# A two-layer feature-interaction kernel: 29 coefficient tiles in the order low, inner, high instead of 30 in the order high, low, inner

**Trace summary.** How to read it: one execution, slowest core, us unless ns; L and a number is a source line. 1 busy time by engine, 2 the same in 40 slices (tenths; PEclk the granted TensorE clock), 3 DMA queues, 4 the chain that set the end, 5 groups by cost and what they waited for, 6 DMA issues and landing times.

```text
span 93.5 us, 3106 instructions
## 1 busy us (share of the span) xinstructions
PE 89.8 (96%) x1292; PEld 86.2 (92%) x1292; DVE 74.2 (79%) x184; ACT 66.0 (71%) x135; POOL 29.1 (31%) x61
## 2 busy tenths in 40 slices
PE   5999999999999999999999999999999999999980
PEld 5999999999999999999999999999988889888870
DVE  1698959999999999999999999100779959999220
ACT  3207679999999476679867667668999769696030
POOL 7100000000593999508999200000039600000000
PEclk9999999999999999999999999999999999999999
DMA  1999998844000002707996970000006786440011
GB/s 37 285 242 357 400 368 212 233 117 124 11 0 0 0 7 44 172 12 163 177 238 59 156 158 12 7 0 7 0 0 130 136 185 98 73 135 3 0 56 56
DMA packets 6128, 10.45 MB, mean 112 GB/s; under 512 B 1754, under 2 KB 4322, under 8 KB 5996
## 3 DMA queue, kind: packets, MB, share of 16 engines
q1 hardware_dynamic: 4466, 7.90, 30.1%
q0 software_dynamic: 1184, 1.91, 12.5%
q10 hardware_dynamic: 464, 0.44, 1.9%
HBM read 6.76 MB, written 0.52 MB: 78 GB/s over the span
## 4 chain that ended last, share of the span: by engine, by line
PE 96%; DVE 1%; issue 0%; DVEq 0%
PE ps L592 48%; PE ps L676 13%; PE ps L679 7%; PE ps L578 5%; PE ps L626 5%; PE ps L627 4%; PE ps L628 4%; PE ps L642 4%; PE ps L657 3%; PE ps L685 1%; PE ps L684 1%; PE ps L683 1%; DVE res L559 0%; DVE still L460 0%; DVEq L558 0%
## 5 line engine op out<-in xcount | busy, mean ns | idle before, releaser
L592 PEld LDWEIGHTS ps<-x_diag,prods 64*92 64x92 f32 (+1 forms) x1024 | 45.1, 163 | 0.6 <-issue 0.6
L592 PE MATMUL ps<-x_diag,prods 64*92 64x54 f32 (+1 forms) x1024 | 45.4, 246 | 0.0
L711 ACT ACTIVATE moments<-ps 105x432 f32<-105x432 f32 (+1 forms) x64 | 30.8, 525 | 16.4 <-PE ps L592 16.4
L568 DVE TENSOR_TENSOR value<-moments,value 128x768 fp32r<-128x768 f32 (+1 forms) x20 | 15.9, 848 | 8.9 <-ACT value L752 8.9
L676 PE MATMUL ps<-value,coef_hi 128*128 128x512 f32 x52 | 18.5, 399 | 0.0
L752 ACT ACTIVATE value<-moments 128x768 fp32r<-128x768 f32 (+1 forms) x20 | 14.1, 757 | 1.6 <-PE ps L679 0.7
L321 POOL DMA_DIRECT2D inner<-moments x15 | 8.6, 580 | 17.2 <-ACT moments L711 17.2
L456 DVE TENSOR_TENSOR prods<-x_ring 128x672 f32<-128x672 f32 (+1 forms) x17 | 13.8, 812 | 0.0
L449 DVE TENSOR_TENSOR prods<-x_ring 128x448 f32<-128x448 f32 (+1 forms) x17 | 10.1, 593 | 2.4 <-DMA x_ring<-x_ext 2.4
L676 PEld LDWEIGHTS ps<-value,coef_hi 128*128 128x128 f32 x52 | 9.7, 187 | 2.2
L727 ACT ACTIVATE d<-ps 128x352 f32<-128x352 f32 x26 | 10.3, 496 | 0.1
(11 more groups left out here) (66 smaller groups left out, 107.9 us busy)
## 6 DMA issues: line engine op xcount, KB each, us to landing
x_ring<-x_ext SPq DMA_DIRECT2D x7, 288.0 KB, 4.2
x_diag<-x_cols SPq DMA_DIRECT2D x24, 54.0 KB, 2.6
w_raw<-w_t SPq DMA_DIRECT2D x1, 896.0 KB, 10.0
w_raw<-w_t SPq DMA_DIRECT2D x1, 768.0 KB, 6.8
inner<-moments POOLq DMA_DIRECT2D x6, 117.0 KB, 7.0
out_t<-res SPq DMA_DIRECT2D x4, 128.0 KB, 2.2
u_raw<-w_t SPq DMA_DIRECT2D x1, 384.0 KB, 7.2
moments<-moments POOLq DMA_DIRECT2D x1, 364.0 KB, 6.8
```

What stands on the lines that cost most here:

```text
L568: nc.vector.tensor_tensor(place[:, :, 1, :], values(c, u0, u1), place[:, :, 0, :].bitcast(F32), ALU.subtract).then_inc(value_lo_ready, 1)
L592: last = nc.tensor.matmul(bank(n + r)[0:out_rows, i * WIDTH:(i + 1) * WIDTH], prods[t % SLOTS_OF_PRODS][rows, g, columns], x_diag[t % DIAG ...
L711: nc.scalar.activation(moments[t // 4][0:rows, MC * half:MC * (half + 1), b0:b0 + NB_BANK], bank(n)[0:rows, 0:PER_BANK * WIDTH].rearrange( ...
```

**Starting point.**

| | before |
|---|---|
| time, median of 3 (lowest, highest) | 95.77 us (95.67, 97.93) |
| the profiled execution: time, span | 95.29 us, 93.5 us |
| granted TensorE clock, mean | 1.0 of full speed |
| busy share of the span: PE, DVE, ACT, POOL | 96%, 79%, 71%, 31% |
| chain of waits that ended last, by engine | PE 96%, DVE 1% |
| the same by line | L592 (moments) 48%, L676 13%, L679 7%, L642 (transposes) 4%, L657 3%, L683 to L685 1% each |
| DMA share of engines, 74 to 76 us and 76 to 78 us | 0.93, 0.70 |

**Reference program.**

```python
def _cin_layer(x_prev, x0, W, b):
    return jnp.einsum('bik,bjk,hij->bhk', x_prev, x0, W) + b[None, :, None]
x1 = _cin_layer(inputs, inputs, W1, b1)      # inputs (512, 26, 32), W1 (128, 26, 26)
x2 = _cin_layer(x1, inputs, W2, b2)          # W2 (128, 128, 26)
y = jnp.sum(jnp.concatenate([x1, x2], axis=1), axis=-1)   # (512, 256)
```

**Change tried.** The column of ones leaves the low tiles (LOW_ROWS 91 instead of 92): the low matmuls have 91 columns of weights, and b1's product with the high fields becomes 13 rows of the last inner tile. The 13 rows (ALONE to HIGH_ROWS) that held zero coefficients in the high tiles now take the sums of 13 high pairs, with a new move, move_over, which overwrites rows that move_cross reads and so waits for it. That leaves 338 rows in 3 inner tiles, 29 tiles in all. BATCHES runs low, inner, high. move_cross is 7 DMAs instead of 3 and goes first on GpSimd's queue; chunk 1's inner moves are all on GpSimd's queue (half were on SyncE's), and SyncE moves low before high.

```diff
@@ -30,7 +30,7 @@
 CONST = LL
 HH = LL + 1
 ALONE = HH
-LOW_ROWS, HIGH_ROWS = LL + 1, HH + HALF
+LOW_ROWS, HIGH_ROWS = LL, HH + HALF
 PAIRS = LL + HIGH_ROWS
 CROSS = HALF * HALF
 DW = LL + CROSS + HH
@@ -64,16 +64,20 @@
 LOW_PLACE, HIGH_PLACE = LOW_MOVED + AA, HIGH_MOVED + BB
-INNER = 4
+INNER = 3
 AABB = AA + BB
-FIRST, LAST = 128 - LOW_PLACE, 128 - HIGH_PLACE
-REST = AABB - FIRST - LAST
-A_FILL, A_REST = cut(A_PIECES, 0, FIRST), cut(A_PIECES, FIRST, AA)
+FIRST, OVER, LAST = 128 - LOW_PLACE, HALF, 128 - HIGH_PLACE
+START = FIRST + OVER
+REST = AABB - START - LAST
+A_FILL, A_OVER, A_REST = cut(A_PIECES, 0, FIRST), cut(A_PIECES, FIRST, START), cut(A_PIECES, START, AA)
 B_REST, B_FILL = cut(B_PIECES, 0, BB - LAST), cut(B_PIECES, BB - LAST, BB)
 S_LOW, S_INNER = HALF, 2 * HALF
 SLOTS = S_INNER + INNER
-INNER_ROWS = REST * HALF
+PAIR_ROWS = REST * HALF
+INNER_ROWS = PAIR_ROWS + HALF
 ROWS = [128] * S_INNER + [128] * (INNER - 1) + [INNER_ROWS - 128 * (INNER - 1)]
 CHUNK = BATCH // 2
@@ -117,11 +121,11 @@
 W2_LOADS = [(0, 12), (12, M)]
-BATCHES = [(0, 3), (3, 6), (6, 9), (9, 11), (11, 13), (13, 16), (16, 19), (19, 22), (22, 24), (24, 26),
-           (26, 29), (29, 30)]
+BATCHES = [(13, 16), (16, 19), (19, 22), (22, 24), (24, 26), (26, 28), (28, 29),
+           (0, 3), (3, 5), (5, 8), (8, 10), (10, 13)]
 SLOTS_OF_PRODS = 3
 DIAGS = 3
-APART = 10
+APART = 11
 DEPTH = 3
 RING = 5
 EARLY = 3
@@ -213,7 +217,7 @@
         moved_high = [sem(f"moved_high{c}") for c in range(CHUNKS)]
         moved_low = [sem(f"moved_low{c}") for c in range(CHUNKS)]
         moved_inner = [sem(f"moved_inner{c}") for c in range(CHUNKS)]
-        moved_inner_rest = sem("moved_inner_rest")
+        moved_over = [sem(f"moved_over{c}") for c in range(CHUNKS)]
         moved_cross = [sem(f"moved_cross{c}") for c in range(CHUNKS)]
         value_hi_ready = sem("value_hi_ready")
         value_lo_ready = sem("value_lo_ready")
@@ -286,7 +290,8 @@
         high_aa = d[:, HALF + NA:M, high_at + 1:high_at + 1 + AA]
         high_bb = d[:, HALF:HALF + NA, high_at + 1 + AA:high_at + 1 + AABB]
-        INNER_AA, INNER_BB = S_INNER * H + NA - FIRST * HALF, S_INNER * H + (AA - FIRST) * HALF
+        INNER_AA, INNER_BB = S_INNER * H + NA - START * HALF, S_INNER * H + (AA - START) * HALF
+        OVER_AA = NA * H + ALONE - FIRST
         FILL_AA, FILL_BB = (S_LOW + NA) * H + LOW_PLACE, HIGH_PLACE - (BB - LAST)
@@ -296,6 +301,11 @@
             queue.dma_start(moments[c][HIGH_PLACE:, MC:MC + HALF, :],
                             moments[c][1 + AABB - LAST:1 + AABB, MC + HALF:MC + M, :]).then_inc(moved_high[c], 16)
+        def move_over(queue, c):
+            queue.wait_ge(moved_cross[c], 16 * CROSS_MOVES)
+            queue.dma_start(moments[c][ALONE:HIGH_ROWS, MC:MC + HALF, :],
+                            moments[c][1 + FIRST:1 + START, MC + HALF:MC + M, :]).then_inc(moved_over[c], 16)
         def move_low(queue, c):
             queue.dma_start(moments[c][LOW_MOVED:LOW_PLACE, HALF:M, :],
                             moments[c][0:AA, 0:HALF, :]).then_inc(moved_low[c], 16)
@@ -306,32 +316,37 @@
         INNER_MOVES = []
         at = 0
-        while at < INNER_ROWS:
-            stop = min(INNER_ROWS, (at // 128 + 1) * 128)
-            pair, third = FIRST + at // HALF, at % HALF
+        while at < PAIR_ROWS:
+            stop = min(PAIR_ROWS, (at // 128 + 1) * 128)
+            pair, third = START + at // HALF, at % HALF
             pairs, thirds = (stop - at) // HALF, HALF
             if third or not pairs:
                 pairs, thirds = 1, min(HALF - third, stop - at)
             INNER_MOVES.append((pair, pairs, third, thirds, at))
             at += pairs * thirds
-        def move_inner(queue, c, m0, m1, moved):
-            for pair, pairs, third, thirds, at in INNER_MOVES[m0:m1]:
+        def move_inner(queue, c):
+            at = PAIR_ROWS % 128
+            queue.dma_start(inner[c][at:at + HALF, PAIR_ROWS // 128, :],
+                            moments[c][0:1, MC + HALF:MC + M, :]).then_inc(moved_inner[c], 16)
+            for pair, pairs, third, thirds, at in INNER_MOVES:
                 source = moments[c][1 + pair:1 + pair + pairs, MC + HALF + third:MC + HALF + third + thirds, :]
                 queue.dma_start(inner[c][at % 128:at % 128 + pairs * thirds, at // 128, :], source
-                                ).then_inc(moved, 16)
+                                ).then_inc(moved_inner[c], 16)
+        SECOND_MOVES = [(0, 5), (5, 9), (9, HALF)]
         def move_cross(queue, c):
             alone = moments[c][ALONE:ALONE + HALF]
             for i in range(2):
-                queue.dma_start(moments[c][ALONE + HALF * i:ALONE + HALF * (i + 1), M:M + MC + 1:MC, :],
-                                alone[:, MC + 2 * i:MC + 2 * i + 2, :]).then_inc(moved_cross[c], 16)
-            queue.dma_start(second[c][0:9 * HALF, :],
-                            alone[:, MC + 4:MC + 13, :]).then_inc(moved_cross[c], 16)
-
-        CROSS_MOVES = 3
-
-        HALF_MOVES = len(INNER_MOVES) // 2
+                for at, m in ((LL, M), (ALONE, MC + M)):
+                    queue.dma_start(moments[c][at + HALF * i:at + HALF * (i + 1), m, :],
+                                    alone[:, MC + 2 * i + (m > M), :]).then_inc(moved_cross[c], 16)
+            for m0, m1 in SECOND_MOVES:
+                queue.dma_start(second[c][9 * m0:9 * m1, :], alone[m0:m1, MC + 4:MC + 13, :]
+                                ).then_inc(moved_cross[c], 16)
+        CROSS_MOVES = 4 + len(SECOND_MOVES)
         def load_diag(queue, t, g0, g1, loaded):
             for bl in range(BL):
@@ -371,9 +386,8 @@
                     load_x(t + 1, 0, GB, x_loaded[t + 1])
             sp.wait_ge(kept, END_FILL)
+            move_low(sp, 1)
             move_high(sp, 1)
-            move_low(sp, 1)
-            move_inner(sp, 1, 0, HALF_MOVES, moved_inner[1])
             for c in range(CHUNKS):
                 for n in range(2):
                     sp.wait_ge(second_ready if n else res_ready, c + 1)
@@ -390,44 +404,47 @@
             pool.wait_ge(w2_lo_ready, len(W2_PARTS))
             pool.wait_ge(w_split, 3)
-            nc.gpsimd.memset(s[:, 0:S_LOW, ALONE:HIGH_MOVED], 0.0).then_inc(placed, 1)
             nc.gpsimd.memset(s[:, SLOTS - 1, ROWS[-1]:], 0.0).then_inc(placed, 1)
             pool.wait_ge(kept, C_FILL + HALF)
             nc.gpsimd.tensor_copy(s[:, S_LOW:S_LOW + NA, LOW_MOVED:LOW_PLACE], d[:, 0:NA, 0:AA]).then_inc(placed, 1)
             nc.gpsimd.tensor_copy(s[:, NA:HALF, HIGH_MOVED:HIGH_PLACE], d[:, NA:HALF, AA:AB_AT]).then_inc(placed, 1)
             nc.gpsimd.tensor_copy(s[:, 0:HALF, 0:1], d[:, 0:HALF, high_at:high_at + 1]).then_inc(placed, 1)
             pool.wait_ge(kept, C_FILL + M)
-            nc.gpsimd.tensor_copy(s[:, S_LOW:S_INNER, CONST:CONST + 1], d[:, HALF:M, high_at:high_at + 1]
+            nc.gpsimd.tensor_copy(sums(S_INNER * H + PAIR_ROWS, 1, HALF, 0, 1), d[:, HALF:M, high_at:high_at + 1]
                                   ).then_inc(placed, 1)
             pairs_at = high_at + 1
-            nc.gpsimd.tensor_copy(s[:, S_LOW:S_LOW + NA, LOW_PLACE:], d[:, HALF:HALF + NA, pairs_at:pairs_at + FIRST]
-                                  ).then_inc(placed, 1)
-            nc.gpsimd.tensor_copy(s[:, NA:HALF, HIGH_PLACE:], d[:, HALF + NA:M, pairs_at + AABB - LAST:pairs_at + AABB]
-                                  ).then_inc(placed, 1)
+            high_a, high_b = d[:, HALF:HALF + NA, pairs_at:], d[:, HALF + NA:M, pairs_at:]
+            nc.gpsimd.tensor_copy(s[:, S_LOW:S_LOW + NA, LOW_PLACE:], high_a[:, :, 0:FIRST]).then_inc(placed, 1)
+            nc.gpsimd.tensor_copy(s[:, 0:NA, ALONE:HIGH_ROWS], high_a[:, :, FIRST:START]).then_inc(placed, 1)
+            nc.gpsimd.tensor_copy(s[:, NA:HALF, HIGH_PLACE:], high_b[:, :, AABB - LAST:AABB]).then_inc(placed, 1)
+            fold(nc.gpsimd, OVER_AA, H, A_OVER, HALF, high_y, 1, NB, high_aa)
             fold(nc.gpsimd, FILL_AA, H, A_FILL, HALF, high_y, 1, NB, high_aa)
             fold(nc.gpsimd, FILL_BB, H, B_FILL, HALF + NA, high_y, NB, 1, high_bb).then_inc(fill_folded, 1)
-            nc.gpsimd.tensor_copy(sums(S_INNER * H, 1, NA, 0, AA - FIRST, HALF),
-                                  d[:, HALF:HALF + NA, pairs_at + FIRST:pairs_at + AA]).then_inc(placed, 1)
+            nc.gpsimd.tensor_copy(sums(S_INNER * H, 1, NA, 0, AA - START, HALF), high_a[:, :, START:AA]
+                                  ).then_inc(placed, 1)
             pool.wait_ge(fill_folded, 1)
+            own(nc.gpsimd, OVER_AA, H, high_aa[:, :, 0:A_MIXED], FIRST)
             own(nc.gpsimd, FILL_AA, H, high_aa[:, :, 0:FIRST])
             own(nc.gpsimd, FILL_BB, H, high_bb, BB - LAST).then_inc(fill_ready, 1)
-            nc.gpsimd.tensor_copy(sums(S_INNER * H + NA, 1, NB, AA - FIRST, BB - LAST, HALF),
-                                  d[:, HALF + NA:M, pairs_at + AA:pairs_at + AABB - LAST]).then_inc(placed, 1)
```

(26 more changed lines are left out.)

**Effect.** Change in run time: +2.7%.

| | before | after |
|---|---|---|
| time, median | 96.01 us | 97.96 us (97.62 to 98.55) |
| ratio after to before | | 1.0268, 95% interval 1.0219 to 1.0317 |
| the profiled execution: time, span | 95.29 us, 93.5 us | 97.62 us, 95.8 us |
| granted TensorE clock, mean | 1.0 | 0.982 |
| last stage: first issue of chunk 1's moves (SyncE) to the end of DVE's last add | 69.05 to 91.36: 22.3 us | 68.01 to 93.70: 25.7 us |

The kernel became slower by 2.7%. The last line of the table is the better measure of where: the stage begins between 68.0 and 69.8 us in all the profiles of this study, of either kernel, and from its beginning on it took 3.4 us longer, though PE had two tiles less to multiply.

The account below looks back on a forecast made before the run. PE was taken to bound the kernel, at 96% of the chain; 0.70 us for tiles and about 0.12 for a transpose give 94.95 us, and 0.2 to 0.4 us of waits lead to 95.2 us, between 94.4 and 96.5.

Parts of the forecast that it names:

- A tile less in each chunk and one transpose less give 0.82 us.: Last stage: one tile fewer per chunk, 0.35 us each, saves 0.70 us; one of 30 transposes about 0.12 us.
- The low tiles, now first, land 7.5 us after the first issue of chunk 1's moves, and PE waits some 0.2 us.: Last stage, chunk 1: 481 KB land at 76.5, splits take nearly 2 us more, so PE waits some 0.2 us.
- The inner moves, all on GpSimd's queue behind seven cross moves, land near 81 us, about when ACT wants them.: Last stage, chunk 1: 0.58 us per issue, the last of 8 inner moves starts at about 78, landing near 81.
- The allowance: Last stage, chunk 1: 0.2 to 0.4 us added for the waits for low and inner moves.
- The strongest way to the slower side, 98 us.: Chunk 1's low and inner moves both 2 us late, PE waits some 3 us; slower by over 2%: 0.08.

**Why the prediction was wrong.**

The prediction was 95.2 us, within 2% of the kernel before with a chance of 0.88. The kernel took 97.96 us, 1.0268 times as long (1.0219 to 1.0317).

**The main cause of the outcome** is the new transfer move_over. It fills rows of the high tiles that the cross moves read, so GpSimd may issue it only when those have landed: for chunk 1 the cross moves landed at 79.7 us, move_over was issued at 79.73 and landed at 83.5, and ACT could split the first high tiles only at 83.59. PE wanted them at about 84.0, and had to stand 1.5 us until the splits were done at 85.48. Behind that the granted clock fell to the lower of its two levels (0.51 of full speed from 86 to 88 us) and six tiles took 3.65 instead of 2.1 us. With move_over of chunk 1 left out, and nothing else changed, the kernel took 95.72 us, 0.9982 of the kernel before (0.993 to 1.0033). The two ratios differ by 0.0286, about 2.7 us: the whole loss hangs on that one transfer.

How much of it is move_over's wait for the cross moves, and how much that one more transfer is asked for late, is not shown: where that wait alone was to be taken away, by letting the cross moves read other rows, the transfers ran otherwise (the low tiles landed 10.45 instead of 7.3 us after the first issue of chunk 1's moves, and move_over 17.1 instead of 15.5), and the kernel took 99.54 us.

GpSimd's wait of 2.78 us ahead of move_over is of the kind that the Trainium skill asks for in "DMA: Bandwidth & Descriptors", under "Two DMAs through the same engine are not ordered": a transfer that depends on another is issued after a wait on the first one's semaphore. By the fit in that page of the Trainium skill, under "Anatomy of one DMA" (2.0 us and the bytes over 436 GB/s), 169 KB would take an estimated 2.4 us; the trace has 3.8 from issue to landing, and the measurement decides.

Step by step:

- *A tile less in each chunk and one transpose less give 0.82 us.* The tiles' price held: 0.35 us a tile also after. What it gave was eaten up by a wait for the inner tiles even without move_over (PE came to them at 83.10 instead of 82.50 us), so that the kernel without that transfer came out even with the kernel before and not faster.
- *The low tiles, now first, land 7.5 us after the first issue of chunk 1's moves, and PE waits some 0.2 us.* Right in size: they landed 7.3 us after it (75.31, first issue 68.01), and PE went on to chunk 1 at 77.35 without a wait.
- *The inner moves, all on GpSimd's queue behind seven cross moves, land near 81 us, about when ACT wants them.* Undersized. They came 13.4 us after the first issue (the forecast was 11.9), ACT started on them at 81.42 and PE waited 0.9 us. The allowance was 0.2 to 0.4 us for all waits. The sum took the end of the issuing and added some 3 us; the last inner move was issued at about 76.4 and the tiles were there 5 us later. To issue the inner moves ahead of the cross moves removed PE's wait for them, but made the kernel 1.0711 times as long as before, because move_over then came later still.
- *The step that failed is one that was left out: move_over.* The forecast timed the low and the inner moves, and gave move_over, which by the description of the change waits for the cross moves, no time at all: the 0.2 to 0.4 us that it allowed for waits hold nothing for the high tiles. From the kernel before it could have been put together: the largest cross move took 7.3 us from issue to landing in chunk 1 (6.6 is the median of both chunks), and a transfer of the size of move_over some 4 us or more (273 KB took 4.5), so, with the last cross move issued some 4 us after the first issue, the high tiles would be there 15 to 16 us after it, while PE, after 29 + 16 tiles, comes to them at about 15 and the splits take nearly 2 more: a wait of some 2 to 3 us, by this estimate. What was measured is a wait of 1.5 us and 1.55 us of low clock behind it. The rows of the kernel before (KB each, median us from issue to landing):

```profile
moments<-moments POOLq DMA_DIRECT2D x1, 273.0 KB, 4.5
...
second<-moments POOLq DMA_DIRECT2D x2, 117.0 KB, 6.6
```

- *The clock.* No step allowed for it. With PE's two waits filled by matmuls that nothing reads, the clock stayed at 1.0, ACT still waited 1.37 us for move_over, and the last stage, from the first issue of chunk 1's moves to the last add, took 24.16 instead of 25.69 us. So of the loss about 1.5 us is the clock's and not the wait's, by one trace of either kernel; by the times it is less sure, with a ratio to the kernel before of 1.0172 (1.0071 to 1.0273) instead of 1.0268.
- *The strongest way to the slower side, 98 us.* The time is the one measured, but the way is not: the low moves were not late, the inner ones by 1.5 us, and the transfer that decided was a third. That this case gave the right time is luck.

Behind this lies the order. Before, chunk 1 asked first for the high tiles (299 KB of moves) and last for the inner ones, at its 27th tile of 30; after, all of some 1.45 MB must have landed by its 17th tile of 29. The new order alone, in the kernel before and with SyncE's transfers in the order of use, took 97.01 us, 1.0194 times as long (1.0127 to 1.026): PE waited for the low tiles and for the high ones, which landed 15.6 us after the first issue. There SyncE spent 7.90 us on issuing inner moves ahead of the high ones, so this price is not a part of the changed kernel's; without move_over the changed kernel, in the same order, lost nothing.

Left open: from the stage's first issue on the changed kernel lost 3.4 us, while its median is some 2 to 2.6 us above that of before; the stage's beginning itself moves by nearly 2 us between profiles, so the part before it is not resolved. Why PE's first wait and the second together brought the clock down was not tried; with the cross moves reading other rows, its mean was 1.0 in two executions, in the profiled one behind waits of 2.67 and 0.81 us, and 0.983 in the two others, about as in the changed kernel. Open, too, is the price of the dependency alone.

**What to carry to other kernels.**

When a change reorders the consumers, list for each transfer the moment at which it is wanted and the moment at which it lands, for all of them, and count a transfer that waits for another as two landings in a row. A wait of 1.5 us on an engine that was 96% of the chain can cost twice that, if the engine's clock falls behind it. A tile saved is worth its matmul time only if the transfers behind it are not wanted sooner than they can land.

**What the runs showed of the hardware that was not expected.**

In the changed kernel the granted clock fell to half after PE had stood idle 0.73 us and, just over 1 us later, 1.33 us, by the rows' idle times. With the cross moves reading other rows, PE stood idle 2.67 and, 5 us later, 0.81 us in the profiled execution, and the clock stayed at 1.0 throughout; two of that kernel's four executions had a mean clock of 0.983, so it does not come out the same each time. With the inner moves issued ahead of the cross moves, where PE waited 3.90 us, it was 0.5 from 90 to 94 us. That the lower level is the one to which PE falls back when it does little agrees with the Trainium skill, "TensorE: Matmul & The Clock Gate", Part 1, where the throttled state is the default and activity releases it.

The transfers of chunk 1, some 1.45 MB between partitions of the same memory, ran at about 100 GB/s (105 GB/s from 67 to 84 us in the kernel after, with two stores among them), and issuing the inner moves first on their queue, 4 us sooner, brought them in only 1.1 us sooner (12.3 against 13.4 us after the first issue).
